# One-hots of three edge stretches on ScalarE, and a new order of VectorE's work within a chunk

**Profile.** How to read it: one execution, slowest core, us unless ns; L and a number is a source line. 1 busy time by engine, 2 the same in 40 slices (tenths; PEclk the granted TensorE clock), 3 DMA queues, 4 the chain that set the end, 5 groups by cost and what they waited for, 6 DMA issues and landing times. The chain is left out here.

```text
span 8836.3 us, 145087 instructions
## 1 busy us (share of the span) xinstructions
PE 6334.6 (72%) x30117; PEld 4108.4 (46%) x30118; DVE 6572.0 (74%) x17527; ACT 2800.8 (32%) x8101; POOL 5221.3 (59%) x5097
## 2 busy tenths in 40 slices
PE   2799677775687875787875777876566665777775
PEld 2344455554454543555552333433445553554554
DVE  9679878786677765777766878787577665888887
ACT  1789100002565643555532433333011011000000
POOL 0000677771677774766654666665577774766664
PEclk6899777777899997999988988888777776766665
DMA  2000455553344443433345767666455555544554
GB/s 71 0 0 0 110 131 131 131 131 72 103 116 115 111 111 88 129 113 112 114 111 156 197 180 192 187 190 146 104 144 142 145 144 92 132 118 120 125 125 96
DMA packets 709587, 1045.70 MB, mean 118 GB/s; under 512 B 293740, under 2 KB 509804, under 8 KB 708844
## 3 DMA queue, kind: packets, MB, share of 16 engines
q0 software_dynamic: 272384, 792.16, 35.2%
q1 hardware_dynamic: 436460, 245.33, 11.2%
HBM read 968.81 MB, written 68.16 MB: 117 GB/s over the span
## 5 line engine op out<-in xcount | busy, mean ns | idle before, releaser
L940 POOL DMA_INDIRECT rows<-table,slots x5088 | 5219.0, 1026 | 2532.6 <-issue 1459.0
L1029 PE MATMUL ps_sum<-rows,onehot 128*128 128x256 f32 (+3 forms) x10176 | 3781.3, 525 | 1342.2 <-DVE rows L1132 432.2
L1029 PEld LDWEIGHTS ps_sum<-rows,onehot 128*128 128x128 f32 x10176 | 2299.6, 238 | 2295.3 <-issue 1301.5
L1140 DVE TENSOR_TENSOR acc<-acc,ps_sum 128x256 f32 (+3 forms) x4208 | 1895.0, 450 | 1158.9 <-DVE acc L1140 465.9
L1084 DVE TENSOR_TENSOR onehot<-iota_row,slots 128x512 f32<-128x512 f32 x1272 | 870.0, 684 | 51.7 <-DMA slots<-slots_by_dst 29.6
L278 PE MATMUL ps_part_half<-tiles_half,lanes_half 128*128 128x440 f16 x3200 | 713.7, 369 | 99.6 <-DVE tiles_half L162 90.0
L966 ACT ACTIVATE raw<-score 128x32 f32<-128x32 f32 (+1 forms) x440 | 96.5, 219 | 1968.2 <-DVE score L1119 1956.5
L1010 PEld LDWEIGHTS ps_own<-sall,turned 128*128 128x128 bf16 x7776 | 422.1, 100 | 613.7 <-issue 527.1
L1010 PE MATMUL ps_own<-sall,turned 128*128 x7776 | 475.7, 170 | 277.6 <-DVE turned L1101 274.0
L174 ACT ACTIVATE lanes_half<-dist_half,code_by_src,neg_code_by_src 128x128 f32<-128x128 f32 x1600 | 659.0, 482 | 46.2 <-ACT dist_half L170 2.1
L1132 DVE TENSOR_TENSOR rows<-rows 128x256 f32<-128x256 f32 x1664 | 658.4, 417 | 0.2 <-issue 0.2
(11 more groups left out here) (332 smaller groups left out, 5738.1 us busy)
## 6 DMA issues: line engine op xcount, KB each, us to landing
rows<-table,slots POOLq DMA_INDIRECT x5088
near<-nodes_by_src SPq DMA_DIRECT2D x440, 128.0 KB
near<-nodes_by_dst SPq DMA_DIRECT2D x416, 128.0 KB
acc<-table SPq DMA_DIRECT2D x147, 128.0 KB
slots<-slots_by_dst SPq DMA_DIRECT2D x832, 4.0 KB
table<-rows_sage_out SPq DMA_DIRECT2D x49, 260.0 KB
x<-acc SPq DMA_DIRECT2D x98, 128.0 KB
acc<-x SPq DMA_DIRECT2D x98, 128.0 KB
```

The source lines that it names most:

```text
L940: pool.indirect_dma_start(rows[:, u % R, j, :], None, T, bass.IndirectOffsetOnAxis(ap=slots[:, u % S, j, 0:1], axis=0)).then_inc(m.gathere ...
L1029: last = pe.matmul(ps_sum[(GC * u + q) % SUMS][:, 0:summed_cols], onehot[:, u % RO, G * q + j, :], rows[:, u % R, G * q + j, 0:summed_cols ...
L1140: dve.tensor_tensor(place, place, ps_sum[(GC * u + q) % SUMS][:, 0:summed_cols].rearrange("p (b w) -> p b w", b=1), ALU.add).then_inc(m.ad ...
```

**Timings so far.**

- time, median of 3 runs: 8847.88 us (8840.07 to 8850.6)
- profiled execution: 8838.07 us, span 8836.3 us, mean granted clock 0.81
- PE / DVE / ACT / POOL busy: 72% / 74% / 32% / 59% of the span

**Reference program.**

```python
# layer 0: attention, 8 heads, by target
exp_s = exp(leaky_relu(scores_src[src] + scores_trg[trg]) - max)
out = segment_sum(proj[src] * exp_s[:, :, None], trg) / denom[trg]
# layer 1: two plain sums
h = segment_sum(x[src], dst)          # then / count, two products, layer norm; twice
# layer 2: 8 heads side by side (512 columns), then one head (256)
e = exp(-leaky_relu(s_src[src] + s_dst[dst]))
h_prime = segment_sum(e[:, None] * h[dst], src)
# layer 3: attention, 4 heads, with self loops
ex = exp(leaky_relu(a_s[src] + a_d[dst]) - amax[dst])
agg = segment_sum(ex[:, :, None] * h[src], dst) / denom
```

**Patch.** In the three weighted stretches of 256 columns (first, fifth, last) the one-hot is made on ScalarE, as Relu(1 - |place - column|): four Abs of 128 columns into a tile `apart`, then one Relu of 512 columns. VectorE's order in a weighted chunk becomes: an addition, a weighting, an addition, and so on in turns, then the mask `turned`, then the scores of the next chunk, whose steps wait for one another. In the two plain stretches the four additions are spread between the one-hot, the node step and the tiles of `make_columns`.

```diff
--- before.py
+++ after.py
@@ -251,11 +251,12 @@
         m.at["nodes"] += 1
         m.at["nodes_stored"] += 32
 
-    def make_columns(self, dve, q, u):
+    def make_columns(self, dve, q, u, between):
         m = self.m
 
         dve.wait_ge(m.cols_used, self.c0 + q - 1)
         for k in range(CG):
+            next(between, None)
             last = make_tiles(dve, m, m.edge[1], self.tiles[:, u % 2, k, :], self.at_tile, q * CG + k)
         last.then_inc(m.cols_built, 1)
 
@@ -814,6 +815,7 @@
     slots_at, gathered_at, nodes_at = list(m.slots_at), list(m.gathered_at), list(m.nodes_at)
     hw = feat // heads if heads else 0
     act_tiles = 1 if feat > D else 0
+    act_onehot = weights and feat <= D
     slot_rows = m.meta[way].rearrange("(p t) k -> p t k", p=P)
     place_of = m.block_of[way] if step is None else m.place_of[way]
     sall = m.sall[m.scores_in]
@@ -828,6 +830,8 @@
         nodes = slots[:].bitcast(F32)
         rows = sb("rows", [P, R, C, width])
         onehot = sb("onehot", [P, RO, C, P])
+        if act_onehot:
+            apart = sb("apart", [P, C, P])
         if weights:
             near = sb("near", [P, NR, C * P], BF16)
             turned = sb("turned", [P, 2, C * P], BF16)
@@ -967,6 +971,24 @@
                                    bias=m.neg_bound[:, 0:1] if mode == "gat" else 0.0,
                                    scale=-1.0 if mode == "neg" else 1.0).then_inc(m.exped, 1)
 
+                def make_onehot(n, i, u):
+                    if not below(n, RO):
+                        act.wait_ge(m.summed, g0 + GC * (n - RO + 1))
+                    wait(act, m.onehot_built, c0 + n)
+                    act.wait_ge(m.slots_in[u % S], in_slots(i, u))
+                    for j in range(C):
+                        last = act.activation(apart[:, j, :], m.iota_row[:], ACT.Abs, bias=nodes[:, u % S, j, 1:2], scale=-1.0)
+                    last.then_inc(m.apart_made, 1)
+                    act.wait_ge(m.apart_made, w0 - m.apart_from + n + 1)
+                    act.activation(onehot[:, u % RO, :, :], apart[:], ACT.Relu, bias=m.ones[:, 0:1], scale=-1.0).then_inc(m.onehot_built, 1)
+                if act_onehot:
+                    for n in range(2):
+                        make_onehot(n, 0, n)
                 if weights:
                     exponentials(0, 0)
 
@@ -979,6 +1001,8 @@
                             weigh(n, u)
                         if weights and not (isinstance(n, int) and n + 1 >= CHUNKS):
                             exponentials(n + 1, u + 1)
+                        if act_onehot and not (isinstance(n, int) and n + 2 >= CHUNKS):
+                            make_onehot(n + 2, i, u + 2)
                         if hooked(n):
                             half.make_lanes(act, n, u)
                         next(steps, None)
@@ -1015,6 +1039,8 @@
                 def sums(n, i, u):
                     if weights:
                         pe.wait_ge(m.weighted, w0 + n + 1)
+                        if act_onehot:
+                            pe.wait_ge(m.onehot_built, c0 + n + 1)
                         if act_tiles:
                             pe.wait_ge(m.act_weighted, at["act_weighted"] + n + 1)
                     else:
@@ -1132,7 +1158,9 @@
                     return dve.tensor_tensor(r, r, wide(w.rearrange("p (h w) -> p h w", w=1), [P, heads, hw]), ALU.mult)
 
                 def add_sums(n, u, blocks):
                     for q in range(GC):
+                        yield
                         k = GC * n + q
                         dve.wait_ge(m.summed, g0 + k + 1)
                         wait(dve, m.added, g0 + k)
@@ -1148,8 +1176,9 @@
                     split_own()
                     for n in range(2):
                         build_turned(n, 0, n)
-                for n in range(2):
-                    build_onehot(n, 0, n)
+                if not act_onehot:
+                    for n in range(2):
+                        build_onehot(n, 0, n)
                 dve.wait_ge(m.vec_step, step_of(dve.memset(m.acc[:, 0:NN * summed_cols], 0.0)))
                 if weights:
                     for sem, done in score_steps(0, 0, 0):
@@ -1164,38 +1193,42 @@
                             blocks = load_blocks(GC * n)
                         last_one = isinstance(n, int) and n + 1 >= CHUNKS
                         last_two = isinstance(n, int) and n + 2 >= CHUNKS
-                        if not below(n, 2):
-                            add_sums(n - 2, u + U - 2, blocks[GC * (u % LC):GC * (u % LC) + GC])
-                        next(node_steps, None)
-                        if not last_two:
-                            if weights:
-                                build_turned(n + 2, i, u + 2)
-                            build_onehot(n + 2, i, u + 2)
+                        adds = iter(()) if below(n, 2) else add_sums(n - 2, u + U - 2, blocks[GC * (u % LC):GC * (u % LC) + GC])
+                        next(adds, None)
                         if weights:
-
-                            scores = iter(()) if last_one else score_steps(n + 1, i, u + 1)
-                            done = next(scores, None)
+                            next(adds, None)
                             dve.wait_ge(m.exped, w0 + n + 1)
                             for j in range(C - act_tiles):
                                 last = weigh(u, j)
-                                if j == C - act_tiles - 1:
-                                    last.then_inc(m.weighted, 1)
-                                if done is not None:
-                                    dve.wait_ge(*done)
-                                    done = next(scores, None)
+                                next(adds, None)
+                            last.then_inc(m.weighted, 1)
+                            rest_of(adds)
+                            if not last_two:
+                                build_turned(n + 2, i, u + 2)
+                            scores = iter(()) if last_one else score_steps(n + 1, i, u + 1)
+                            done = next(scores, None)
+                        else:
+                            next(adds, None)
+                        if not last_two and not act_onehot:
+                            build_onehot(n + 2, i, u + 2)
+                        if not weights:
+                            next(adds, None)
+                        next(node_steps, None)
+                        if weights:
                             while done is not None:
                                 dve.wait_ge(*done)
                                 done = next(scores, None)
                         if hooked(n):
-                            half.make_columns(dve, n, u)
+                            half.make_columns(dve, n, u, adds)
+                        rest_of(adds)
                         next(node_steps, None)
                     rest_of(node_steps)
 
                 loop(dve, body)
                 steps.settle()
                 blocks = load_blocks(GC * CHUNKS)
-                add_sums(CHUNKS - 2, W.LAST + U - 2, blocks[0:GC])
-                add_sums(CHUNKS - 1, W.LAST + U - 1, blocks[GC:2 * GC])
+                rest_of(add_sums(CHUNKS - 2, W.LAST + U - 2, blocks[0:GC]))
+                rest_of(add_sums(CHUNKS - 1, W.LAST + U - 1, blocks[GC:2 * GC]))
                 dve.wait_ge(m.added, g0 + W.GROUPS)
                 if build is not None:
                     half.decode(dve, step_of)
@@ -1213,6 +1246,7 @@
         m.at["wchunk"] += CHUNKS
     if act_tiles:
         m.at["act_weighted"] += CHUNKS
+        m.apart_from += CHUNKS
     for u in range(CHUNKS):
         m.gathered_at[u % R] += 16 * C
         m.slots_at[u % S] += 16
@@ -2660,6 +2694,8 @@
         m.nodes_turned = sem("nodes_turned")
         m.nodes_copied = sem("nodes_copied")
         m.nodes_stored = sem("nodes_stored")
+        m.apart_made = sem("apart_made")
+        m.apart_from = 0
         m.turned_built = sem("turned_built")
         m.own_scored = sem("own_scored")
         m.scored = sem("scored")
```

**After the run.** Run time went down by 3.2%.

The kernel takes 8561.26 us (8555.34 to 8566.84), against 8848.82 us for the kernel before on the same chip: a ratio of 0.9677, 95% interval 0.966 to 0.9694, 287.6 us less.

A forecast was written before the change was run, and what follows sets the result against it. GpSimd's gather rate bounds the first and fifth stretch, VectorE holds back the last; gains of 70 us (last), 10 us (first) and 35 us (second to fifth), about 115 us, give 8735 us, range 8620 to 8835.

The forecast's parts named there:

- taking half of the last stretch's saving: Last stretch: of 145 us saved over 208 chunks, only 70 us counted, as chunks without node work already run at gather rate.
- The cap that the prediction gave: Last stretch: GpSimd's waits for row buffers limit the gain to near 136.1 x 1.29 = 175 us.
- The saving per chunk: Last stretch, VectorE: one-hot and filled gaps saved, less what the score steps give back, net about 0.7 us a chunk.
- the gaps between the additions: Last stretch, VectorE: weighting slides into the gaps between additions, 83.9 us over 161 chunks, 0.52 us a chunk.
- The score steps: Last stretch, VectorE: until now between weightings, they run in sequence and give back two gaps of about 0.2 us.
- the one-hot, 0.685 us: Last stretch: VectorE loses a one-hot of 685 ns per chunk.
- That VectorE work taken from the first and fifth stretch would buy little: First and fifth stretch: they run at GpSimd's gather rate, about 5.2 us a chunk; 10 us gained in the first.
- The second to fifth stretch were priced at 35 us together: Second to fifth stretch: weights ready earlier and row buffers free sooner gain 35 us.
- ScalarE's four Abs of 389 ns and Relu of 722 ns: ScalarE: four Abs of about 390 ns and a Relu over 512 columns, 2.3 us a chunk, fit within 5.2 us.
- the way to a slower kernel: ScalarE's one-hot and node work delay the exponential, VectorE waits before weighting; 0.3 us over 636 chunks, about 9040 us; slower 0.11.

**Why the prediction was wrong.**

The direction was right, the size was not: 113.8 us of gain were forecast (8848.8 to 8735), 287.6 measured, and the time lies outside the range. **The main cause of the measured outcome** is that VectorE, the bound of the last stretch (the last layer's edges), got 0.92 us faster in the chunks in which nothing but the edge work holds it up, 3.78 us in place of 4.70, and that the saving counted in every chunk, with node work or without, until GpSimd's gathers nearly became the bound. The stretch's gathers took 152.5 us less, 53% of the 289 us that all six stretches lost. Of these, 120.8 us are time in which GpSimd no longer sat idle, mostly for row buffers to come free, and 31.7 us are shorter gathers. The experiments part it: the new order alone gave 95.8 us there, the one-hot on ScalarE alone 93.1 us, both 152.5 us. One thing moved along and was not tried by itself: TensorE's mean granted clock in that stretch went from 0.65 to 0.72 of full speed and its products from 589 to 541 ns. VectorE's additions had waited for TensorE for 39.7 us in 1000 us, so this can have been the smaller part only.

**The step that failed: taking half of the last stretch's saving, since "the others already run at the gather rate".** The prediction found 145 us that VectorE would save there and halved it, as node work falls into half of the chunks only. What one gather costs says nothing of the rate at which chunks pass when a backlog is being worked off. Node work comes in batches of 30 chunks, in the kernel before in chunks 2 to 16 of each. Worked out from the traces, as means over five batches: the time from the end of a chunk's last gather (its record on GpSimd) to its first weighting, at some places of the batch, and the length of a batch.

```
chunk of the batch      0     5    10    15    20    25    29   batch, us
before, us           15.8  16.5  23.4  27.0  17.2  13.4  11.3   188.2
after, us             8.1   6.7   9.7  16.0  10.2   6.4   3.4   162.5
```

Before, weighting runs 11 to 27 us behind the gathers and never catches up: in the chunks without node work it goes at 4.70 us a chunk (a fifth of all distances between first weightings are this short or shorter), faster than the 5.2 us in which rows arrive, and eats the lag that node work built up. Time taken from such a chunk shortens the lag too, and with it the batch. With the one-hot moved only in the chunks without node work the stretch lost 37.3 us, only in the others 51.4 us, in all 93.1 us. It did not count in full: 0.60 us a chunk, from 4.70 to 4.10, would be 62 us over the 103 chunks without node work.

The cap that the prediction gave, about 175 us of waits of GpSimd, was not passed, but in part by luck. Of the 393.4 us of idle time before the stretch's gathers, some 253 us stand before as many gathers in the first and second stretch as well, where GpSimd hardly waits for buffers; so about 140 us could be won there, and 120.8 were. The 31.7 us of shorter gathers came from outside the cap.

**The saving per chunk was also undersized**, 0.7 us forecast and 0.92 measured. The same distance is 4.15 us with the new order alone, 4.10 us with the one-hot moved alone, and 4.58 us with the whole change but the additions of a chunk all first. A chunk of the kernel before, VectorE in order of time (start, length; L1140 is an addition, L1084 the one-hot; mask, scores and weightings are left out between 8002.76 and 8005.21):

```profile
8000.52 0.41 DVE L1140 TENSOR_TENSOR acc<-acc,ps_sum 128x260 f32 x1
8001.14 0.42 DVE L1140 TENSOR_TENSOR acc<-acc,ps_sum 128x260 f32 x1 [0.21 <-DVE acc L1140]
8001.78 0.42 DVE L1140 TENSOR_TENSOR acc<-acc,ps_sum 128x260 f32 x1 [0.21 <-DVE acc L1140]
8002.42 0.43 DVE L1140 TENSOR_TENSOR acc<-acc,ps_sum 128x260 f32 x1 [0.21 <-DVE acc L1140]
...
8003.02 0.69 DVE L1084 TENSOR_TENSOR onehot<-iota_row,slots 128x512 f32<-128x512 f32 x1
...
8005.21 0.42 DVE L1140 TENSOR_TENSOR acc<-acc,ps_sum 128x260 f32 x1
```

And one of the kernel after (L1168 is an addition, L1158 a weighting, L1127 the mask, L1140 to L1143 the three score steps):

```profile
8144.18 0.43 DVE L1168 TENSOR_TENSOR acc<-acc,ps_sum 128x260 f32 x1
8144.52 0.42 DVE L1158 TENSOR_TENSOR rows<-rows 128x256 f32<-128x256 f32 x1
8144.86 0.42 DVE L1168 TENSOR_TENSOR acc<-acc,ps_sum 128x260 f32 x1
8145.19 0.42 DVE L1158 TENSOR_TENSOR rows<-rows 128x256 f32<-128x256 f32 x1
...
8146.87 0.46 DVE L1127 TENSOR_SCALAR turned<-near,part_col 128x512 bf16<-128x512 bf16 x1
8147.25 0.15 DVE L1140 TENSOR_TENSOR mine<-ps_own,rows 128x16 f32<-128x16 f32 x1
8147.44 0.17 DVE L1142 SCALAR_TENSOR_TENSOR mine<-mine 128x16 f32<-128x16 f32 x1
8147.65 0.17 DVE L1143 TENSOR_TENSOR score<-mine,ps_own 128x16 f32<-128x16 f32 x1
8147.96 0.42 DVE L1168 TENSOR_TENSOR acc<-acc,ps_sum 128x260 f32 x1
```

Records of operations that need not wait for each other overlap by about 0.08 us, so each of the eight additions and weightings of the chunk after costs 0.34 us and not its 0.42. Two additions that wait for one another start 0.64 us apart. So the 0.21 us of idle time that the profile shows between them cost 0.30 us, and an addition followed by a weighting takes 0.68 us, almost nothing more than the addition with its wait did. Summed over the two chunks, from start to start, additions and weightings take 0.89 us less, and the one-hot's 0.60 us are gone; the three score steps, now in sequence, take 0.46 us more and the mask 0.12 us more. The first addition of the next chunk hides the exponential. The mis-sized term is thus the gaps between the additions, which the prediction priced at 0.52 us a chunk by their idle time: 0.89 measured. The score steps, two gaps of 0.2 us forecast, were about right, and the one-hot, 0.685 us, was slightly too high.

**That VectorE work taken from the first and fifth stretch would buy little failed too.** The two lost 30.7 and 28.2 us, where 10 us were forecast for the first. They do run at the gather rate, but that rate was not fixed: GpSimd's mean gather in the first stretch went from 1007 to 969 ns, in 832 gathers about 32 us. With the one-hot moved and the old order kept it was 974 ns, with the order alone 996. Part of a gather is time in which VectorE holds it up (the last section). The prediction had no term for that; over all six stretches the gathers' durations fell by 99 us, a third of the gain.

**The second to fifth stretch were priced at 35 us together and gave 106**, 14.2 + 41.6 + 22.2 + 28.2. Putting the old order back in the two plain stretches alone made the kernel 45 us slower, 8606.6 us: in the third the additions, spread between other work, wait less, and in the second the gathers are shorter. The fourth stretch, 1437.0 us of gathers before and 1414.8 after, stood at 1434.5 us with the whole change but the additions of a chunk all first, no longer in turns with the weightings: its gain is that of the turns.

**What held**: ScalarE's four Abs of 389 ns and Relu of 722 ns, 2.28 us a chunk against 2.3 estimated, stay off the path; VectorE waits 1.1 us in 900 us for the exponential, so the way to a slower kernel did not come about.

**What to carry to other kernels.**

Where a ring of buffers lies between two engines, measure how far the consumer is behind at the end of a period: if it never catches up, work taken from the iterations that look free shortens the whole as well, up to the producer's own pace. Put dependent short operations in turns with independent ones, since each wait between two of them is then filled. With all else in place the turns were worth 117 us here (8678.3 against 8561.3 us), more than moving a 0.68 us operation to an idle engine, 66 us (8627.5 against 8561.3). Price such a wait by the distance of the starts and not by the idle time that the profile shows. An engine that issues indirect gathers has a pace that depends on what VectorE reads, so "bound by the gathers" is not a floor until gathers have been seen undisturbed.

**What the runs showed of the hardware.**

VectorE's operations on SBUF lengthen GpSimd's gathers. A stretch of the kernel before, in order of time:

```profile
1402.27 0.43 DVE L1140 TENSOR_TENSOR acc<-acc,ps_sum 128x265 f32 x1 [0.21 <-DVE acc L1140]
...
1402.68 0.95 POOL L940 DMA_INDIRECT rows<-table,slots  x1 [0.30 <-issue]
1402.91 0.43 DVE L1140 TENSOR_TENSOR acc<-acc,ps_sum 128x265 f32 x1 [0.21 <-DVE acc L1140]
...
1403.66 0.67 DVE L1084 TENSOR_TENSOR onehot<-iota_row,slots 128x512 f32<-128x512 f32 x1
...
1403.93 1.22 POOL L940 DMA_INDIRECT rows<-table,slots  x1 [0.30 <-issue]
...
1404.36 0.41 DVE L1132 TENSOR_TENSOR rows<-rows 128x256 f32<-128x256 f32 x1
```

Beside additions, one of whose two inputs lies in PSUM, the gather takes 0.95 us; beside a one-hot and weightings, both inputs in SBUF, 1.22 us. Counted over the first stretch, without some twenty gathers at either end, by what ran on VectorE in a gather's first 0.9 us: gathers, mean ns, how many took over 1000 ns, and the time beyond 950 ns of all of them.

```
                                  gathers   mean   >1000   beyond 950, us
before: neither                       313    945       0    0.0
before: a one-hot                     199   1050      77   20.5
before: weighting, no one-hot         274   1047     163   27.0
one-hot alone: neither                398    946       0    0.1
one-hot alone: weighting              395   1002     119   21.8
after: neither                        245    953      10    1.2
after: weighting                      543    977     124   15.6
```

No gather counted of the kernel before that ran beside neither was lengthened; the ten of the kernel after ran beside the mask `turned`. Which of the gathers beside a one-hot or a weighting are lengthened is decided by the order of the starts. Counted in the same traces, by whether such an operation was running when the gather began, with more than 0.2 us to go, or began only after the gather (gathers that began beside the mask, or beside an operation with less to go, are in neither column; "one-hot alone" has the one-hots on ScalarE and VectorE's order as before):

```
                  running, over 0.2 us to go     began after the gather
                    gathers   mean   >1000       gathers   mean   >1000
before                  178   1174     178            72    946       0
one-hot alone            82   1093      82           101    948       1
after                   119   1066     116           277    949       0
```

Over these and two more kernels (the new order alone, and the whole change with the additions of a chunk all first) it is 664 of 671 gathers against 1 of 906. The delay grows with what the operation has left: medians of 0.11 us with 0.25 us to go, 0.28 us with 0.40 and 0.38 us with 0.50. So a gather waits for the operation that is under way when it begins, and not for one that comes later. In turns with additions most gathers beside a weighting meet none under way, or one with little to go (424 of the 543 after), and without the one-hot the longest delays are gone.

The Trainium skill, SBUF — State Buffer, "SBUF: two separate sides", says that VectorE and GpSimd share a pair of SBUF ports under an exclusive lock, which goes to whichever instruction starts first, for the whole of it; a VectorE operation with two SBUF inputs takes it against a GpSimd operation that reads SBUF. The trace agrees as to which operations do harm (0 of 313 gathers lengthened without them, 240 of 473 with them) and as to the order (178 of 178 with the operation well under way, 0 of 72 where it began after the gather). That the ports are what the gather waits for was not tried by itself.
